# Routing of the third token group ahead of its turn, and the last group's attention sums ahead of the one before, in a fused attention and mixture-of-experts kernel

## The chip, the cores and the metric

The kernel runs on one core of one Trainium2 chip. The metric is the device time of one execution in microseconds (us). Engines are named as in the profile: PE is TensorE, DVE is VectorE, ACT is ScalarE, POOL is GpSimd, SP is SyncE, which here only starts transfers.

## The reference

`x` is 16 x 256 x 128, so 4096 tokens of 128 channels. Every token is layer-normalised to `xn`, and the result is `x + attention(xn) + experts(xn)`.

```python
q, k, v = (split_heads(xn @ W.T + b) for each of q, k, v)          # 16 heads of 8
f(t) = exp(t/sqrt(8) @ R - 0.5 * sum((t/sqrt(8))**2))               # feature map
kv = einsum('bhnd,bhne->bhde', f(k), v)                             # sums per batch of 256 tokens
z = 1 / (sum(f(q), -1) + 1e-8)
attention = einsum('bhnd,bhde,bhn->bhne', f(q), kv, z) @ Wo.T + bo  # heads joined

probs = softmax(xn @ router_w.T)                                    # 8 experts
top_w, top_idx = top_k(probs, 2); top_w /= sum(top_w) + 1e-9
experts = sum over the two: top_w * (relu(xn @ w1[e].T + b1[e]) @ w2[e].T + b2[e])   # 128 -> 512 -> 128
```

## The kernel before, in words

The tokens are cut into eight groups (g = 0 to 7) of 512, each of four tiles of 128 tokens (`GT = 4`, `NG = 8`). The numbers of groups in function calls count from 0, so the "third group" of the change is g = 2. The pieces in which x is loaded differ from groups: piece 2 holds the tiles 8 to 15, which are groups 2 and 3. Each engine has its own program, written out by hand in a fixed order; semaphores tie them together, and nothing reorders at run time.

What a group goes through before its experts can be worked on:

- DVE `moments` (mean and variance of a piece), ACT `deviation` (square root by logarithm and exponential), DVE `scales`, ACT `normed` (four normalised tiles and the float16 high part), DVE `low_part` (the rest in float16).
- PE `transposes`, ACT `transposed` (the copy to `xT`), PE `router` (logits), DVE `choose` (best two experts, semaphore took_ready), PE `positions` (counts of earlier tokens for the same expert), DVE `place` (slot_i, the destination row of each token, semaphore slots_known).
- POOL, line L288: four indirect transfers `scatter(0, g)` that write the group's tiles to their rows in `slot_dram`, and four more, `scatter(1, g)`, for the second expert of each token. Between them one small add at L295 marks the rows as second. POOL's order is scatter(0, 0), scatter(0, 1), scatter(1, 0), scatter(0, 2), scatter(1, 1) and so on to scatter(1, 7).

Attention of a group: PE `project_q`, `project_k`, `project_v`, `exponents_q`, `exponents_k` and `exponents_b` (closing both exponents); ACT `square` and `features` (the exponentials); DVE `values`; PE `sums`; DVE `key_values`; PE `numerators`; DVE `weigh` (division); PE `turn`; ACT `attended`; PE `project_out`; DVE `residual` (adds into `xin`). For g >= 2 this runs in the steps `pe_step` and `dve_step` and the loop of ACT, with the routing of group h = g + 2 woven in.

Beside it the expert weights are split into float16 high and low parts (`weights_high` on ACT, `weights_low` on DVE). When the last counts are in, DVE's `tile_counts`, `tile_order` and `tile_tables` work out which expert each of 72 expert tiles belongs to. SP waits for those tables and for all 64 scatters, and loads tiles of 128 rows from `slot_dram`; then 72 expert tiles run (`slots`, `layer1`, `layer2` on PE; `seed`, `rows`, `hidden`, `output` on ACT; `fetch_set` and `low` on DVE; a scatter to `y_dram` on POOL), and at the end both results per token are read back, weighted and added. `fetch_set(0, ...)` in `first_sets` and `residual(7)` stand in DVE's queue ahead of the wait for the first expert tile; `fetch_set(1, ...)` behind it, since it overwrites what the scatters read.

All matrix products are issued by the helper at line L902, so their rows carry that line.

Of the kernel before, what the change touches and what calls it, by code (L numbers as in the profile page):

```python
# [41 lines left out]
def build(nc, x, wq, wk, wqT, wkT, wvT, woT, bq, bk, bv, bo, R, rwT, w1T, b1, w2T, b2, out):  # L42
    T = x.shape[0] * x.shape[1]
    NJ = T // P
    GT = 4
    GN = GT * P
    NG = NJ // GT
# [15 lines left out]
    with ExitStack() as ctx:  # L63
# [328 lines left out]
        def _(ac):  # L392
# [4 lines left out]
            def deviation(q):  # L397
                ac.wait_ge(S["stats"], q + 1)
                tiles = slice(*PIECES[q])
                ac.activation(lnv[:, tiles], veps[:, tiles], ACT.Ln).then_inc(S["logs"], 1)  # L400
                ac.wait_ge(S["logs"], q + 1)
                ac.activation(rs0[:, tiles], lnv[:, tiles], ACT.Exp, scale=-0.5).then_inc(S["rs_ready"], 1)
# [65 lines left out]
            transposed(1)  # L468
            ac.wait_ge(S["consts"], at["kb_rows"])
            ac.activation(b2_rows, zeros16[:, 0:C].unsqueeze(1).to_broadcast([P, E, C]), ACT.Copy).then_inc(S["rows_clear"], 1)  # L470
            ac.wait_ge(S["bpq_ready"], 1)
            features(0)
            deviation(2)
            square(S["q_proj"], 1, q2[:, :], 0, S["q_sq"])
            normed(2)
            square(S["k_proj"], 1, k2[:, :], 1, S["k_sq"])
            transposed(2)
            normed(3)
            deviation(3)
            ac.wait_ge(S["w1_in"], 16)  # L480
# [90 lines left out]
        def _(ve):  # L571
# [214 lines left out]
            low_part(1)  # L786
            split_folded()
            split_biases()
            choose(1)
            place(1)  # L790
            moments(2, a=12)
            output_bias()
            values(0)
            scales(2)
            moments(3, b=20)
            low_part(2)
            key_values(0)
            moments(3, a=20)
            values(1)
            choose(2)  # L800
            weigh(0)
            place(2)
            low_part(3)
            scales(3)
            key_values(1)
            moments(4, b=28)
# [7 lines left out]
            def dve_step(g):  # L814
                h = g + 2
                values(g)
                weigh(g - 1)
                if h < NG:
                    choose(h)
                if h == NG:  # L820
                    tile_counts()
                if g == NG - 1:
                    tile_tables()
                    gate_exponents()
                key_values(g)
                if h < NG:
                    place(h)
                if h + 1 < NG:
                    low_part(h + 1)
                residual(g - 1)  # L830
                if g == 2:
                    scales(4)
                    weights_low(0, 2)
                if 3 <= g < NG - 1:
                    weights_low(3 * g - 7, 3 * g - 4)
                if g == NG - 2:
                    tile_order()

            for g in range(2, NG):
                dve_step(g)  # L840
            weigh(NG - 1)
            weights_low(2 * NG - 2, 2 * NG)
            ve.wait_ge(S["experts_known"], 1)
            ve.wait_ge(S["b2_in"], 32)
# [55 lines left out]
        def _(pe):  # L900
# [74 lines left out]
                for n_, (a, b) in enumerate(((WH, 0), (WH, 1), (WL, 0))):  # L975
                    mm(bank[1][:, :], a[:, PQ, :], xT[:, b, ds(g * GN, GN)], start=(n_ == 0))

            def exponents_k(g):
                if g:
                    pe.wait_ge(S["k_feat"], g)  # L980
                for j in range(GT):
                    o = bank[2][:, j * P:(j + 1) * P]
                    hi, lo = (xT[:, b, ds(g * GN + j * P, P)] for b in range(2))
                    mm(o, hi, WH[:, PK, :], start=(j == 0))
                    mm(o, hi, WL[:, PK, :])
                    mm(o, lo, WH[:, PK, :])
                    mm(o, ones16[:, :], kb_rows[:, :])
# [54 lines left out]
            def pe_step(g, exponents=True):  # L1042
                h = g + 2
                if exponents:
                    exponents_q(g)
                    exponents_k(g)
                if h < NG:
                    transposes(h)
                if h == NG:
                    totals()  # L1050
                project_v(g)
                numerators(g - 1)
                exponents_b(g)
                if g == NG - 1:
                    order_row()
                if h < NG:
                    router(h)
                if g < NG - 1:
                    project_q(g + 1)
                turn(g - 1)  # L1060
                sums(g)
                if g < NG - 1:
                    project_k(g + 1)
                project_out(g - 1)
                if h < NG:
                    positions(h)
# [13 lines left out]
            pe.wait_ge(S["folds_split"], 1)  # L1080
            exponents_q(0)
            pe.wait_ge(S["bpq_ready"], 1)
            exponents_k(0)
            positions(1)
            exponents_b(0)
            project_v(0)
            project_q(1)
            sums(0)
            project_k(1)
            exponents_q(1)  # L1090
            exponents_k(1)
            transposes(2)
            project_v(1)
            numerators(0)
            router(2)
            exponents_b(1)
            positions(2)
            project_q(2)
            sums(1)
            project_k(2)  # L1100
# [59 lines left out]
                    m = mm(o[:, :], id16[:, :], wsets[:, 0:F], start=True, stop=True)  # L1160
                m.then_inc(S["banks_set"], 1)

            numerators(NG - 1)
            set_banks(hidden_bank[:2])
            turn(NG - 1)
            project_out(NG - 1)
# [38 lines left out]
```

## Time and profile before

| | |
|---|---|
| median of 3 runs | 242.15 us (241.93 to 242.31) |
| profiled execution, its own time | 242.93 us |
| its span in the trace | 241.2 us |
| PE busy | 199.3 us (83%) |
| DVE busy | 193.5 us (80%) |
| ACT busy | 185.2 us (77%) |
| POOL busy | 149.2 us (62%) |

The span is the time from the first to the last instruction in the trace; the execution's own time holds some start and end around it. Busy shares are means over stages with different limits: the first 107 us are attention and routing, 110 to 222 us the expert tiles, the rest the final sum. In rows of the order of time the columns are start and duration in us, then engine, line, operation, output<-inputs with shapes, how many were merged, and in brackets the idle time before with what ended it.

### The profile page before, as it was taken

The page shows a single profiled execution, that of the slowest core. Times are in us where ns is not written, and L with a number is a line of the kernel's source. Part 1 is how long each engine was busy: PE and PEld are TensorE (multiplying, and loading weights), DVE is VectorE, ACT ScalarE, POOL GpSimd, SP SyncE. Part 2 cuts the span into 40 slices and gives each one's busy share as a digit, 9 for nine tenths or more (in the row PEclk, how much of TensorE's full clock was granted, in tenths as well). Part 3 has the DMA queues.
Part 4 walks back from the last instruction along what each step waited for, and adds up shares of the span by engine and source line. Part 5 has one row for each costly group of instructions (what it writes and reads, how often), then busy time and mean ns, then how long its engine had stood idle before and what let it go on. Part 6 is the DMA issues. An engine that isn't in the chain of part 4 may idle for free.

```text
span 241.2 us, 7632 instructions
## 1 busy us (share of the span) xinstructions
PE 199.3 (83%) x2766; PEld 179.6 (74%) x2766; DVE 193.5 (80%) x557; ACT 185.2 (77%) x442; POOL 149.2 (62%) x179
## 2 busy tenths in 40 slices
PE   0298889799999998846899999999999999999000
PEld 0256666678878876724799999999999999999000
DVE  2785786979769759675898888888888888887895
ACT  2573887988885653114699999999999999998960
POOL 6516747777777777740366666666666677777300
PEclk9999999999999999797999999999999999999855
DMA  5997111111111154113334343443436951411584
GB/s 138 315 420 311 46 45 39 57 48 56 47 57 48 62 153 125 45 45 71 79 105 114 102 124 100 113 114 104 113 104 173 282 163 55 126 46 51 165 254 132
DMA packets 36019, 28.62 MB, mean 119 GB/s; under 512 B 4864, under 2 KB 33552, under 8 KB 35728
## 3 DMA queue, kind: packets, MB, share of 16 engines
q1 hardware_dynamic: 30768, 18.96, 27.4%
q0 software_dynamic: 4352, 9.05, 11.0%
q8 instruction: 22, 0.36, 0.7%
q10 hardware_dynamic: 864, 0.14, 0.3%
q14 instruction: 13, 0.11, 0.1%
HBM read 15.91 MB, written 12.23 MB: 117 GB/s over the span
## 4 chain that ended last, share of the span: by engine, by line
PE 50%; POOL 23%; DVE 10%; issue 8%; DMA 4%; ACT 2%; DVEq 1%; ACTq 1%; SPq 0%; POOLq 0%
PE bank L902 45%; POOL slot_dram L288 21%; PE bank L1118 3%; DVE xin L895 2%; DVE xin L891 2%; DMA wnat<-in_wk 2%; PE bank L916 1%; DMA slot_dram<-xs,slot_i 1%; POOL xs L295 1%; DVE xT L862 1%; ACT xT L424 1%; ACTq L396 1%; DVEq L892 1%; DMA xg<-slot_dram 1%; ACT wraw L566 1%
## 5 line engine op out<-in xcount | busy, mean ns | idle before, releaser
L311 POOL DMA_INDIRECT y_dram<-xT,xg x72 | 76.0, 1056 | 43.3 <-ACT xT L536 36.6
L288 POOL DMA_INDIRECT slot_dram<-xs,slot_i x64 | 63.2, 987 | 28.8 <-issue 16.2
L862 DVE SCALAR_TENSOR_TENSOR xT<-bank,xT 128x512 f16<-128x512 f32 x72 | 49.8, 692 | 12.5 <-ACT xT L530 10.2
L902 PE MATMUL bank<-xs,xT 128*128 128x128 f16 x648 | 45.3, 219 | 1.3 <-DVE xT L862 1.2
L902 PE MATMUL bank<-xT,xs 128*128 128x128 f16 x648 | 45.6, 221 | 0.0
L530 ACT ACTIVATE xT<-bank 128x512 f16<-128x512 f32 x72 | 43.2, 600 | 0.9 <-PE bank L902 0.9
L769 DVE COPY xs<-wsets 128x2184 int16 x54 | 39.0, 723 | 3.2 <-DMA xg<-slot_dram 2.8
L902 PEld LDWEIGHTS bank<-xs,xT 128*128 128x128 f16 x648 | 38.4, 98 | 1.7 <-DVE xT L862 1.6
L902 PEld LDWEIGHTS bank<-xT,xs 128*128 128x128 f16 x648 | 39.0, 99 | 0.0
L524 ACT ACTIVATE bank<-xs 128x512 f32<-128x512 f32 x54 | 32.2, 596 | 2.1 <-DVE xs L769 2.0
L902 PE MATMUL bank<-xT 128*128 128x128 f16 x432 | 30.5, 221 | 0.0
L516 ACT ACTIVATE xT<-bank 128x256 f16<-128x256 f16 x72 | 27.2, 377 | 2.6 <-PE bank L1118 2.6
L902 PEld LDWEIGHTS bank<-xT 128*128 128x128 f16 x432 | 26.1, 99 | 0.0
L1118 PE MATMUL bank<-id,xg 128*128 128x128 f16 x144 | 19.9, 220 | 3.4 <-DMA xg<-slot_dram 3.4
L536 ACT ACTIVATE xT<-bank 128x128 f32<-128x128 f32 x72 | 20.1, 279 | 1.4 <-PE bank L902 1.3
L916 PE MATMUL bank<-id,xs 128*128 128x128 f16 x64 | 5.7, 240 | 12.2 <-POOL idle_no L281 10.8
L902 PE MATMUL bank<-xT,WH 128*128 128x512 f16 x48 | 15.5, 407 | 0.0
L902 PE MATMUL bank<-WH,xT 128*128 128x128 f16 x128 | 15.3, 225 | 0.0
L443 ACT ACTIVATE feat<-bank,bqk 128x512 f32<-128x512 f32 x16 | 11.0, 686 | 5.6 <-PE bank L902 5.5
L447 ACT ACTIVATE feat<-bank,bpq 128x512 f32<-128x512 f32 x8 | 5.5, 685 | 11.8 <-PE bank L902 11.8
L1118 PEld LDWEIGHTS bank<-id,xg 128*128 128x128 f16 x144 | 11.1, 99 | 4.5 <-DMA xg<-slot_dram 4.0
L916 PEld LDWEIGHTS bank<-id,xs 128*128 128x128 f16 x64 | 4.5, 107 | 13.2 <-POOL idle_no L281 10.7
(169 smaller groups left out, 399.7 us busy)
## 6 DMA issues: line engine op xcount, KB each, us to landing
xg<-slot_dram SPq DMA_DIRECT2D x72, 66.0 KB
wraw<-y_dram SPq DMA_DIRECT2D x16, 256.0 KB, 3.9
wraw<-in_w1T SPq DMA_DIRECT2D x1, 2048.0 KB, 10.8
wraw<-in_w2T SPq DMA_DIRECT2D x1, 2048.0 KB, 14.8
out<-xin SPq DMA_DIRECT2D x8, 256.0 KB, 2.4
xin<-in_x SPq DMA_DIRECT2D x3, 512.0 KB, 5.7
y_dram<-xT,xg POOLq DMA_INDIRECT x72
slot_dram<-xs,slot_i POOLq DMA_INDIRECT x64, 2.3
```

The costliest lines, as they stand in the source:

```text
L288: po.indirect_dma_start(out=slot_dram, out_offset=bass.IndirectOffsetOnAxis(ap=slot_i[:, k, j:j + 1], axis=0), in_=xs[:, j, :], in_offset= ...
L311: po.indirect_dma_start(out=y_dram, out_offset=bass.IndirectOffsetOnAxis(ap=xg[:, t, 2 * C:2 * C + 2].bitcast(I32), axis=0), in_=yb[:, t % ...
L443: ac.activation(dst, bank[src][:, :], ACT.Square, scale=1.0 / WS, bias=bqk[:, b:b + 1]).then_inc(done, 1)
L516: ac.activation(xgT[:, b, :, :].rearrange("p s c -> p (s c)"), bank[b][:, 0:P].bitcast(F16), ACT.Copy).then_inc(S["slots_ready"], 1)
L524: ac.activation(hidden_bank[u][:, :].rearrange("p (f n) -> p f n", f=FC), wset[u][:, WSET - 2 * FC:].bitcast(F32).unsqueeze(2).to_broadcas ...
L530: ac.activation(hh[:, u % 2, :], hidden_bank[u][:, :], ACT.Relu).then_inc(S["hh_ready"], 1)
L536: ac.activation(yb[:, u, :], bank[4 + u % 2][:, 0:C], ACT.Copy, scale=1.0 / (WS * WS)).then_inc(S["y_out"], 1)
L769: ve.tensor_copy(wset[u].bitcast(I16), wset_ints[:, ds(e, WSET)]).then_inc(S["set_ready"], 1)
L862: ve.scalar_tensor_tensor(hl[:, u % 2, :], hidden_bank[u][:, :], 0.0, hh[:, u % 2, :], ALU.max, ALU.subtract).then_inc(S["hl_ready"], 1)
L902: return pe.matmul(o, l, r, start=start, stop=stop, skip_group_check=True)
L916: last = pe.transpose(o[:, to:to + P], xs[:, g * GT + j, s * C:(s + 1) * C], id16[:, :])
L1118: m = pe.transpose(o[:, s * P:(s + 1) * P], xg[:, ds(t, 1), s * C:(s + 1) * C].rearrange("p a c -> p (a c)"), id16[:, :])
```

## The change

It moves calls in the written orders; no instruction is added or removed, apart from `exponents_k(0)` being issued in two halves with `positions(1)` between them.

For group 2: DVE computes the second half of piece 2's moments ahead of choose(1) and the scales right behind it, low_part(2) ahead of values(0), choose(2) and place(2) ahead of weigh(0). ACT normalises group 2 before the features of group 0. PE transposes group 2 ahead of sums(0), routes it ahead of the exponents of group 1, and counts positions ahead of numerators(0).

For the last group (g = 7): PE issues sums(7) before turn(6), and numerators(7) before project_out(6); DVE does key_values(7) before the tile tables and weigh(7) before the gate exponents and residual(6).

```diff
@@ ScalarE
+            deviation(2)
+            normed(2)
             ac.wait_ge(S["bpq_ready"], 1)
             features(0)
-            deviation(2)
             square(S["q_proj"], 1, q2[:, :], 0, S["q_sq"])
-            normed(2)
+            transposed(2)
             square(S["k_proj"], 1, k2[:, :], 1, S["k_sq"])
-            transposed(2)
             normed(3)
             deviation(3)
@@ VectorE
             split_biases()
+            moments(2, a=12)
             choose(1)
+            scales(2)
             place(1)
-            moments(2, a=12)
             output_bias()
+            low_part(2)
             values(0)
-            scales(2)
             moments(3, b=20)
-            low_part(2)
             key_values(0)
             moments(3, a=20)
+            choose(2)
             values(1)
-            choose(2)
-            weigh(0)
             place(2)
             low_part(3)
+            weigh(0)
             scales(3)
@@ VectorE, dve_step(g)
                 if h == NG:
                     tile_counts()
+                key_values(g)
                 if g == NG - 1:
                     tile_tables()
+                    weigh(g)
                     gate_exponents()
-                key_values(g)
@@ VectorE, behind the steps
-            weigh(NG - 1)
             weights_low(2 * NG - 2, 2 * NG)
@@ TensorE
-            def exponents_k(g):
+            def exponents_k(g, first=0, end=GT):
-                for j in range(GT):
+                for j in range(first, end):
@@ TensorE, pe_step(g)
                 exponents_b(g)
                 if g == NG - 1:
                     order_row()
+                    sums(g)
                 if h < NG:
                     router(h)
                 if g < NG - 1:
                     project_q(g + 1)
                 turn(g - 1)
-                sums(g)
                 if g < NG - 1:
+                    sums(g)
                     project_k(g + 1)
+                else:
+                    numerators(g)
                 project_out(g - 1)
@@ TensorE, the first groups
-            exponents_k(0)
+            exponents_k(0, 0, 2)
             positions(1)
+            exponents_k(0, 2)
             exponents_b(0)
             project_v(0)
             project_q(1)
+            transposes(2)
             sums(0)
             project_k(1)
+            router(2)
             exponents_q(1)
             exponents_k(1)
-            transposes(2)
             project_v(1)
+            positions(2)
             numerators(0)
-            router(2)
             exponents_b(1)
-            positions(2)
             project_q(2)
@@ TensorE, behind the steps
-            numerators(NG - 1)
             set_banks(hidden_bank[:2])
             turn(NG - 1)
```

## Rows read from the trace of the kernel before

**Rows 1.** The chain that ended last: shares of lines, then start, us, what

```profile
PE bank L902 45%; POOL slot_dram L288 21%; PE bank L1118 3%; DVE xin L895 2%; DVE xin L891 2%; DMA wnat<-in_wk 2%; PE bank L916 1%; DMA slot_dram<-xs,slot_i 1%; POOL xs L295 1%; DVE xT L862 1%; ACT xT L424 1%; ACTq L396 1%; DVEq L892 1%; DMA xg<-slot_dram 1%; ACT wraw L566 1%
...
104.91 2.50 DMA slot_dram<-xs,slot_i
...
108.55 1.83 DMA xg<-slot_dram
```

**Rows 2.** GpSimd in order of time; the last row is from the waits

```profile
23.41 0.96 POOL L288 DMA_INDIRECT slot_dram<-xs,slot_i  x1 [1.35 <-DVE slot_i L639]
...
32.49 0.96 POOL L288 DMA_INDIRECT slot_dram<-xs,slot_i  x1 [0.30 <-issue]
37.02 1.15 POOL L288 DMA_INDIRECT slot_dram<-xs,slot_i  x1 [3.58 <-DVE slot_i L639]
...
47.62 0.96 POOL L288 DMA_INDIRECT slot_dram<-xs,slot_i  x1 [0.30 <-issue]
...
POOL slot_dram L288 <- DVE slot_i L639: 10.4, 3, 5.5
```

**Rows 3.** DVE in order of time, 19 to 45 us

```profile
19.54 0.19 DVE L616 COPY lg<-bank 128x32 f32<-128x32 f32 x1 [1.25 <-PE bank L902]
...
23.05 0.86 DVE L590 BATCH_NORM_STATS2 st<-xin 128x6 f32<-128x128 f32 x4
...
26.72 0.17 DVE L604 SCALAR_TENSOR_TENSOR shift<-mv,rstd 128x8 f32<-128x8 f32 x1
...
29.26 0.69 DVE L609 TENSOR_TENSOR xs<-xn,xs 128x512 f16<-128x512 f32 x1 [1.14 <-ACT xs L416]
...
32.68 0.19 DVE L616 COPY lg<-bank 128x32 f32<-128x32 f32 x1 [0.32 <-PE bank L902]
...
34.26 0.19 DVE L626 TENSOR_TENSOR took<-picks 128x32 f16<-128x32 f32 x1
...
36.53 0.22 DVE L639 TENSOR_REDUCE slot_i<-ppick 128x8 int32<-128x64 f32 x1
...
44.12 0.22 DVE L639 TENSOR_REDUCE slot_i<-ppick 128x8 int32<-128x64 f32 x1
```

**Rows 4.** ACT in order of time: features(0), normed(2), features(1)

```profile
23.95 0.69 ACT L447 ACTIVATE feat<-bank,bpq 128x512 f32<-128x512 f32 x1 [4.04 <-PE bank L902]
...
26.92 1.65 ACT L411 ACTIVATE xn<-xin,shift,rstd 128x128 f32<-128x128 f32 x4
...
35.20 0.67 ACT L447 ACTIVATE feat<-bank,bpq 128x512 f32<-128x512 f32 x1
```

**Rows 5.** PE in order of time, 19 to 45 us

```profile
19.36 1.01 PE L902 MATMUL bank<-xT,WH 128*128 128x512 f16 x2
...
25.25 0.59 PE L902 MATMUL bank<-xT,WH 128*128 128x512 f16 x2
...
36.41 1.16 PE L902 MATMUL bank<-att,feat 128*128 128x128 f32 x8 [0.96 <-ACT feat L449]
...
44.48 0.61 PE L916 MATMUL bank<-id,xs 128*128 128x128 f16 x8 [1.05 <-DVE slot_i L639]
```

**Rows 6.** Busy us by engine in a stretch: PE, PEld, DVE, ACT, POOL; granted clock, DMA

```profile
47.00:57.00 10.00, 10.00 (x103) 8.06 (x102) 8.27 (x37) 8.84 (x18) 7.57 (x10) 1.00 0.16 50
```

**Rows 7.** One DVE subtraction and one GpSimd add, in order of time

```profile
62.86 0.68 DVE L609 TENSOR_TENSOR xs<-xn,xs 128x512 f16<-128x512 f32 x1
62.91 0.68 POOL L295 TENSOR_TENSOR xs<-xs,t_const 128x4 int32<-128x4 int32 x1
```

**Rows 8.** The last group: PE's turn(6), then DVE, in order of time

```profile
97.59 0.66 PE L1033 MATMUL bank<-id,att 128*128 128x128 f32 x4 [2.02 <-DVE att L704]
...
102.90 0.29 DVE L698 TENSOR_SCALAR zz<-bank 128x32 f32<-128x32 f32 x2 [0.29 <-PE bank L902]
...
107.45 0.69 DVE L675 TENSOR_TENSOR xin<-bank,xin 128x512 f32<-128x512 f32 x1
110.90 1.37 DVE L769 COPY xs<-wsets 128x2184 int16 x2 [2.76 <-DMA xg<-slot_dram]
```

## The prediction

> **What bounds the kernel now.** I read the chain of waits that ended last first, because busy shares cannot say where an edit of this size counts. In it [rows 1] the reader is to see three stretches: GpSimd's scatters of the routed rows (L288) carry it from 37.02 us until the last one is issued at 104.91 and lands at 107.41; SyncE then fetches the first expert tile, landed at 110.38; and from 118 us TensorE's expert tiles carry 103 us that the change does not touch. So what the change can win is what it takes out of the scatter stretch, and whatever comes after must be ready to use it.
>
> Then GpSimd's order of time [rows 2]. Its queue is fixed: first scatters of group g (four), then second scatters of group g-1 (one small add and four more). The rhythm is 0.96 us for a scatter and 0.30 of issue. There are two holes: 1.35 us of idle ahead of group 1's scatters at 23.41, and 3.58 us ahead of group 2's at 37.02, both waiting for DVE's slot_i. The wait occurs three times in all, 10.4 us (the third is the start of group 0), so after 37.02 GpSimd never waits for slots again. The hole at 37 is 3.27 us wide against the rhythm: the scatter ahead of it ends at 32.49 + 0.96 = 33.45, the next could start at 33.75.
>
> **The first part: routing of group 2.** I follow new times through the queues, with durations from [rows 3 to 5]. DVE idles 1.25 us until choose(1) at 19.54. moments(2, a=12) takes 1.57 us (23.05 to the end of veps at 24.62) and now fills that idle: it begins at about 18.2, the next operation starts 0.1 us before it has ended, and choose(1) slips 0.15 us, to about 19.7, and ends 21.7. scales(2) takes 0.77 (26.12 to 26.88) and is over at 22.4; its input, ScalarE's deviation(2), now stands behind a clearing copy that ends at 19.9, in time. TensorE: positions(1) comes two of the four column blocks of exponents_k earlier and then waits some 0.3 us for took; the remaining blocks, exponents_b(0) and all after them slip by about 0.1 us. place(1) is then held by scales(2) ahead of it and not by its counts: it starts at 22.35 and ends at 22.8 instead of 23.13, and group 1's scatters start at 23.1. **First gain: 0.31 us.**
>
> ScalarE: normed(2) goes ahead of features(0). It needs scales(2), starts at 22.45 instead of 26.92, takes 2.31 us (26.92 to 29.23) and ends at 24.8. Queued behind it is features(0), which started at 23.95: it slips 0.75 us to 24.7, its second half ends at 25.85, and sums(0) needs that. It costs nothing, since values(0), whose end sums(0) waits for too, is ready only at 26.3. low_part(2) runs at 24.8 instead of 29.26; DVE still idles a little ahead of it. transposes(2) on TensorE then comes behind project_q(1) at 26.0, the copy transposed(2) on ScalarE (1.02 us) at 26.8, and router(2) behind sums(0) and project_k(1) at 28.1. sums(0) behind the transposes slips by 0.15 us. DVE reaches choose(2) only after values(0), two halves of moments(3) and key_values(0), at 29.45: DVE's own queue sets it, about 1 us after the logits. Before it was 32.68 [rows 3]. took follows 1.77 us later (32.68 to 34.45) at 31.2, positions(2) is on TensorE at 31.3 after 0.5 us of idle there, values(1) stands ahead of place(2), and place(2) runs 32.0 to 32.5, where it ended at 36.75. With 0.28 us from slots to scatter (23.13 to 23.41) the slots are usable at 32.75. GpSimd, itself 0.31 earlier, can begin at 33.44. So the hole closes, with 0.7 us to spare. **Second gain: 3.27 us.** The scatter at 37.02 took 1.15 where its neighbours take 0.96 [rows 2]; without the long idle ahead I count the 0.19 as gained too. A bound for this is 0 below and 0.19 above.
>
> **What is late next.** Group 3's scatters stood at 47.62 and are now wanted at 44.0; place(3) ended at 44.34 [rows 3] and would, unmoved, give 44.62, which leaves 3.0 us of gain instead of 3.58. But its chain moves. normed(3) and the first weight copies on ScalarE, which kept features(1) waiting until 35.20 [rows 4], are over by 32.6, so features(1) follows its exponents at 33.6, and sums(1), which sat idle 0.96 us for it until 36.41 [rows 5], starts at about 35.2. project_k(2), turn(0), transposes(3), the copy and router(3) follow in TensorE's order, 1.2 us earlier. weigh(0), moved behind place(2), must be done for turn(0): it ends near 34.75, in time for 36.8. place(3) then ends at about 43.1, 0.6 us ahead of need. Group 4's place at about 53.3 in this trace had 4.9 us to spare and keeps over 1. transposes(4) at 44.48 waits for place(3) as well [rows 5], and from 47 us TensorE is busy 10.00 of 10 us [rows 6], so the whole attention stretch moves up by about 1.2 us.
>
> **A lock between DVE and GpSimd.** The small add between scatters normally takes 0.21 us; at 62.91 it took 0.68, and it ended 0.05 us after a DVE subtraction with two SBUF inputs that had begun at 62.86 [rows 7]. The shift changes which DVE operations such adds meet. There are eight; one more or one fewer such meeting is 0.47 us. I take 0.2 us lost, ends +0.67 and -1.0. The Trainium skill, page SBUF — State Buffer, "SBUF: two separate sides", has the port pair of the two engines as an exclusive lock held for the whole instruction, also against a DVE operation with two SBUF inputs; by that rule the row is a blocked add, the trace agrees, and if all eight adds met one the loss would be 3.3 us.
>
> **The second part: the last group.** Landing of the first tile would be at 110.38 - 3.6 = 106.8, and DVE would begin its next expert sets at 107.3 instead of 110.90. Unmoved, DVE's chain ends with fetch_set(0) at 107.51 and residual(7) at 108.14, 2.76 us before it is needed [rows 8]: it would cut the gain by 0.8 us. This is the cover that the edit has to provide. The middle's 1.2 us alone leave a margin of 0.4. Beyond that, sums(7) fills part of the 2.02 us in which TensorE idled before turn(6) at 97.59; key_values(7) then follows weigh(6) directly at 97.5, tile_tables run 97.8 to 99.7, numerators(7) stand behind turn(6) and are done at 99.2, and weigh(7) starts at 99.7 instead of 102.90. Queued behind it, gate_exponents end at 101.9, which ScalarE's exponentials need before attended(7); residual(6) ends at 102.5, two weight subtractions at 103.8, fetch_set(0) at about 105.4, residual(7) at 106.1. With the middle's shift these are 104.2 and 104.9. tile_tables end 0.3 us later than now, still 5 us before SyncE needs them. **Third gain: 0 on the path**; the tail is hidden by the scatters by about 2 us.
>
> After the fetch the same instructions run, on DVE's path, up to 118 us, and all behind is unchanged: 0.
>
> **Sum.** 0.31 + 3.27 + 0.19 - 0.2 = 3.57, so 3.6 us. The profiled execution took 242.93 us (span 241.2, 1.73 around it), which gives 239.3 and a span of 237.6. The median of the runs is 0.78 us below the profiled one: 242.15 - 3.6 = 238.55 us. A difference under 0.2%, 0.5 us, is about what a measurement of this kernel cannot tell from none.
>
> **The rivals.**
> A. The gap closes in part: place(2) or place(3) comes late by up to 1.5 us, since half a dozen queued waits were estimated. For it: choose(2) and place(2) have only 0.7 us to spare and place(3) 0.6. The gain is 1.8 to 3.1 us: 239.1 to 240.4. 17%.
> B. DVE's tail becomes the bound, if the middle does not move up and the reordered tail gains nothing: 242.15 - (3.6 - 0.8) = 239.35; one more us of delay makes it 240.4. 5%.
> C. Nothing changes: group 2's slots stay where they are, because a wait earlier in the order (the moments behind the load of x, or normed(2) behind scales(2)) eats the lead. Against it: moments(2, b=12) stands ahead of choose(0), waits for the same load and did not hold it up. 242.15. 3%.
> D. Slower, by one mechanism: TensorE stays at its lower level. Pairs of 512-column matmuls took 1.01 us at 19.36 (1.2 GHz by 427 ns a matmul) and 0.59 at 25.25 (2.4 GHz), though the column of the granted clock reads 1.00 in both [rows 5]; the change puts a new idle of 0.3 us into the busy stretch ahead of that rise. If the rise came only after the next 6 us of matmul work, that work would take 6 us more, and place(3) would come up to 6 us later than the 43.1 expected. It decides from place(3) = 47.34 on, 4.2 us later than expected: there GpSimd starts group 3 as late as now. At 49.1 the kernel is at 242.15 + 1.8 = 243.9. The Trainium skill, TensorE: Matmul & The Clock Gate, "What's actually happening", has the array at half rate when it has idled and at full rate when it has been busy; by that rule this rival needs the short idle to postpone the rise. 5%.
> E. More than expected: the adds that met DVE operations meet none, and scatters stretched above their usual 0.96 (37.02 is one of nine) come out shorter: 4.0 to 4.5 us, 237.65 to 238.15. 5%.
> The forecast itself, a gain of 3.1 to 4.0 us, has 65%: 238.15 to 239.05 is its own range.
>
> **How the numbers follow.** 238.55 is the likeliest. From 237.9 to 240.2 lie the forecast, most of A and B and half of E, some 85% by the list, taken as 80% for the small margins. Faster: 65 + 17 + 5 + 5 = 92%; same, C: 3%; slower, D: 5%.
>
> **What would show it.** Right: GpSimd's idle before group 2's scatters gone, those at 33.2 to 33.6; group 1's at 23.1; group 3's directly behind, at 44.0; the last scatter issued at 101.1 to 101.6; DVE waiting for the first tile, not the tile for DVE; sums(1) at 35.2. The argument is wrong if GpSimd waits for slot_i ahead of group 2 or 3, if the 512-column pairs still take 1.01 us past 26 us, or if more adds are stretched to 0.68.

## The result: 0.6% faster, less than half of the forecast

The changed kernel took 240.59 us (median of 6; 240.16 to 241.49) against 242.23 us for the kernel before (median of 6): a ratio of 0.9939, 95% interval 0.9917 to 0.9961. That is 1.64 us less, where 3.6 were forecast; 240.59 lies above the range of 237.9 to 240.2. Two later comparisons of the same pair gave 0.9933 (0.9903 to 0.9963; 242.03 to 240.09 us) and 0.9926 (0.9903 to 0.9949; 242.77 to 240.90 us), so 1.6 to 1.9 us.

The profiled execution took 240.23 us with a span of 238.5, against 242.93 and 241.2 before: 2.7 us between the two traces, though only 1.6 between the medians. That difference is part of the story.

GpSimd in order of time in the changed kernel, and its wait for slots (us in total, times, the longest); the rows answer to those of [rows 2]:

```profile
23.18 0.96 POOL L288 DMA_INDIRECT slot_dram<-xs,slot_i  x1 [1.12 <-DVE slot_i L639]
...
33.51 0.96 POOL L288 DMA_INDIRECT slot_dram<-xs,slot_i  x1 [0.30 <-issue]
...
43.84 0.96 POOL L288 DMA_INDIRECT slot_dram<-xs,slot_i  x1 [0.30 <-issue]
...
POOL slot_dram L288 <- DVE slot_i L639: 7.1, 2, 6.0
```

The hole ahead of group 2 is gone: its scatters follow the ones before at the usual 0.30 us, at 33.51 instead of 37.02, and group 3's start at 43.84 instead of 47.62. DVE in order of time, for [rows 3] and [rows 8]:

```profile
29.39 0.18 DVE L616 COPY lg<-bank 128x32 f32<-128x32 f32 x1
...
32.23 0.22 DVE L639 TENSOR_REDUCE slot_i<-ppick 128x8 int32<-128x64 f32 x1
...
42.82 0.22 DVE L639 TENSOR_REDUCE slot_i<-ppick 128x8 int32<-128x64 f32 x1
...
104.03 0.69 DVE L675 TENSOR_TENSOR xin<-bank,xin 128x512 f32<-128x512 f32 x1
107.98 1.37 DVE L769 COPY xs<-wsets 128x2184 int16 x2 [3.26 <-DMA xg<-slot_dram]
```

choose(2) starts at 29.39 (29.45 forecast), place(2) ends at 32.45 (32.5), place(3) at 43.04 (43.1), and DVE waits 3.26 us for the first expert tile. TensorE, for [rows 5]: sums(1) no longer waits for the features. The 512-column pair at 19.36 is the one of [rows 5].

```profile
19.36 1.01 PE L902 MATMUL bank<-xT,WH 128*128 128x512 f16 x2
...
35.07 1.16 PE L902 MATMUL bank<-att,feat 128*128 128x128 f32 x8
```

The chain that ended last, for [rows 1], with the last scatter from its issue to its landing and the load of an expert tile:

```profile
101.70 2.82 DMA slot_dram<-xs,slot_i
105.66 1.80 DMA xg<-slot_dram
```

Along this pair of traces the lead is 3.51 us at group 2, 3.78 at group 3, 3.21 at the issue of the last scatter, 2.92 where DVE begins its next expert sets and 2.7 at the end. Three things are to be explained: the lead lost after group 3, the medians that lie closer than the traces, and whether each part of the change did its share.

### The profile page after: what moved, and what is told of

Same layout as the page of the kernel before. It is cut to its first block, busy times and chain, and to the rows that moved or that the text cites. A ratio compares the mean times of both kernels' runs of the same rounds, so it can differ in the third digit from the quotient of the medians.

```text
span 238.5 us, 7632 instructions
## 1 busy us (share of the span) xinstructions
PE 197.5 (83%) x2766; PEld 177.6 (74%) x2766; DVE 193.3 (81%) x557; ACT 185.4 (78%) x442; POOL 149.4 (63%) x179
## 4 chain that ended last, share of the span: by engine, by line
PE 45%; POOL 27%; DVE 11%; issue 10%; ACT 2%; DMA 2%; DVEq 1%; SPq 0%; POOLq 0%
PE bank L902 42%; POOL slot_dram L288 25%; PE bank L1122 3%; DVE xin L895 2%; DVE xin L891 2%; DMA slot_dram<-xs,slot_i 1%; DVE xT L862 1%; DVEq L892 1%; DMA xg<-slot_dram 1%; POOL xs L295 1%; ACT xn L411 1%; DVE xs L609 1%; ACT wraw L566 1%; DVE st L590 1%; ACT xT L424 0%
## 5 line engine op out<-in xcount | busy, mean ns | idle before, releaser
L288 POOL DMA_INDIRECT slot_dram<-xs,slot_i x64 | 64.4, 1007 | 25.8 <-issue 16.5
L769 DVE COPY xs<-wsets 128x2184 int16 x54 | 39.2, 727 | 3.7 <-DMA xg<-slot_dram 3.3
L411 ACT ACTIVATE xn<-xin,shift,rstd 128x128 f32<-128x128 f32 x32 | 13.1, 484 | 3.0 <-DVE shift L604 3.0
```

The source lines that it names most:

```text
L288: po.indirect_dma_start(out=slot_dram, out_offset=bass.IndirectOffsetOnAxis(ap=slot_i[:, k, j:j + 1], axis=0), in_=xs[:, j, :], in_offset= ...
L411: last = ac.activation(xn[:, b, i, :], xin[:, j, :], ACT.Identity, scale=rstd[:, j:j + 1], bias=shift[:, j:j + 1])
L769: ve.tensor_copy(wset[u].bitcast(I16), wset_ints[:, ds(e, WSET)]).then_inc(S["set_ready"], 1)
```

## The experiments

Each was timed beside the kernel before, several together on one chip; the ratio (with its 95% interval) and the medians of that comparison are given. The single execution `before_t2` has a trace and no comparison.

**The change once more, and its two parts.** No edit; then the routing of group 2 without the last group's order; then the last group's order alone.

> The changed kernel a second time, unchanged, for a second trace and more times. The lock theory (GpSimd's scatters are held while DVE runs an operation with two inputs, above all the weight subtractions at L685) expects the same: no wait for slot_i ahead of groups 2 and 3, three to five scatters of 1.4 to 1.5 us, and in each of these an L685 or a two-input operation that ends 0.23 us before the scatter does. Time 240.0 to 241.2 us, 1.0 to 2.2 us under the kernel before. The rival, that the missing microsecond comes from TensorE's clock after the longer wait for the first tile, expects the difference between executions in the stretch from 107 to 118 us and not in the scatters.

Measured: 240.09 against 242.03 us, 0.9933 (0.9903 to 0.9963), as expected in time. Three scatters were long (1.49, 1.50 and 1.35 us), and each ended 0.22 or 0.23 us after an L685.

> Only the routing of group 2 is moved; the last group stays in its old order. If the scatters and not the tail set the end, the tail's chain is done at about 106.8 us (108.14 less the 1.3 us by which the middle moved up), while the first tile lands at 107.5: the time is that of the changed kernel within 0.4 us. If the second part carries gain of its own, it is over 0.5 us slower than the changed kernel.

Measured: 239.39 against 242.03 us, ratio 0.9894 (0.9862 to 0.9927). Not level with the whole change but 0.7 us faster (the two intervals overlap from 0.9903 to 0.9927). Both theories missed this.

> Only the last group's order is moved. GpSimd's hole of 3.6 us ahead of group 2 stays, the scatters end at 106 us as in the kernel before, and the tail only waits longer for the first tile: same as the kernel before within 0.5 us. The rival, that a shorter tail changes which DVE operations meet the last scatters, expects up to 0.5 us either way.

Measured: 242.09 against 242.03 us, 0.9993 (0.9967 to 1.0020). By itself it changes nothing, as expected. Its trace, however, has group 2's scatters at 35.67 us and not at 37.02, in a program that is the same as the kernel before up to 94 us.

**The kernel before, again.** No edit.

> The kernel before, unchanged, for a second trace. Theory: the execution profiled before the prediction was one in which TensorE rose from 1.2 to 2.4 GHz late (its 512-column pair took 1.01 us at 19.36), and most executions rise earlier, as the one with only the last group's order moved did (0.59 us at 19.01, the same program up to there). Then GpSimd starts group 2 at about 35.7 us instead of 37.02, with the last scatter at about 103.5 and a span near 240.2. The rival, that the 1.3 us in that run came from the moved order or from the scatters, expects 37.0 again.

> The kernel before once more, for its trace. Clock theory: either TensorE's pair at 19 us takes 0.59 and group 2's scatters start at 35.5 to 35.7 with a time of 241.6 to 242.1, or it takes 1.01 and they start at 37.0 with a time near 242.9; nothing between goes with the wrong one. The rival, that the start of group 2 does not follow the pair, is shown by any other pairing.

TensorE's 512-column pair and GpSimd's scatters of groups 1 and 2, in order of time, in the second trace of the kernel before:

```profile
18.96 0.59 PE L902 MATMUL bank<-xT,WH 128*128 128x512 f16 x2
...
22.38 0.96 POOL L288 DMA_INDIRECT slot_dram<-xs,slot_i  x1 [0.30 <-issue]
...
35.56 1.15 POOL L288 DMA_INDIRECT slot_dram<-xs,slot_i  x1 [3.15 <-DVE slot_i L639]
```

And in the third:

```profile
19.33 0.59 PE L902 MATMUL bank<-xT,WH 128*128 128x512 f16 x2
...
22.45 0.96 POOL L288 DMA_INDIRECT slot_dram<-xs,slot_i  x1 [0.39 <-DVE slot_i L639]
...
36.03 1.16 POOL L288 DMA_INDIRECT slot_dram<-xs,slot_i  x1 [3.56 <-DVE slot_i L639]
```

Where the pair takes 0.59 us (2.4 GHz) instead of the 1.01 of [rows 5] (1.2 GHz), group 1's scatters need not wait until 23.41, and group 2's start 1.0 to 1.5 us earlier than in [rows 2]. Those executions took 241.78 and 242.00 us, spans 240.0 and 240.2; the one profiled first took 242.93 and is the only one of five with the pair at 1.01 among the programs that match the kernel before in that stretch (37.02 against 35.52, 35.56, 35.67 and 36.03 in the others). The expectation that nothing lies between 35.7 and 37.0 was wrong; 36.03 does. The pairing of a fast pair with an early group 2 held each time.

In the changed kernel it makes no difference to the start of these two groups. The changed kernel with the gates and the tile counts moved (below) had the fast pair, and its group 1 still starts at 23.20:

```profile
18.94 0.59 PE L903 MATMUL bank<-xT,WH 128*128 128x512 f16 x2
...
23.20 0.96 POOL L288 DMA_INDIRECT slot_dram<-xs,slot_i  x1 [1.12 <-DVE slot_i L639]
```

moments(2) ahead of choose(1) and scales(2) ahead of place(1) hold the slots there. In 14 traces with the new routing group 1 starts at 23.05 to 23.22 and group 2 at 33.37 to 33.60. So in executions with the early rise group 1 comes 0.8 us later than before, and group 2 only 2.0 to 2.5 us sooner (35.56 or 36.03 less 33.51), not 3.5.

From group 3 on the new order is not untouched. In three of the 13 traces of the new routing without extra matmuls the pair was fast, TensorE then waited 1.05 to 1.11 us for DVE's took, and the granted clock read 0.50 at 22 to 24 us (1.2 GHz). The third trace of the changed kernel is one:

```profile
19.27 0.59 PE L902 MATMUL bank<-xT,WH 128*128 128x512 f16 x2
...
21.63 0.21 PE L902 MATMUL bank<-took,before 128*128 128x32 f16 x1 [1.11 <-DVE took L626]
...
42.52 0.69 DVE L609 TENSOR_TENSOR xs<-xn,xs 128x512 f16<-128x512 f32 x1
42.60 1.44 POOL L288 DMA_INDIRECT slot_dram<-xs,slot_i  x1 [0.30 <-issue]
44.34 0.96 POOL L288 DMA_INDIRECT slot_dram<-xs,slot_i  x1 [0.30 <-issue]
```

The shifted work puts a DVE subtraction onto the scatter at 42.6, and group 3 starts at 44.34, in the other two at 44.61 and 44.63; in the other eleven traces it is 43.70 to 43.93. With two more fast pairs TensorE waited 1.45 and 1.46 us and the clock stayed at 1.00, so the wait alone does not decide.

**TensorE kept busy from the start.** 60 matmuls ahead of its first transposes, in both kernels:

```diff
+            for _ in range(60):
+                mm(bank[0][:, 0:P], id16[:, :], before[:, :], start=True, stop=True)
             pe.wait_ge(S["rw_ready"], 1)
             transposes(0)
```

> The kernel before, with 60 matmuls of 128 columns into an unused bank ahead of TensorE's first transposes, where it idles until 10.7 us, so that it is at 2.4 GHz from its first real work in every execution. Clock theory: the executions that rose late (group 2's scatters at 37.0 us) are gone and all look like the early ones or better: the 512-column pair at about 18 takes 0.59 us, group 2's scatters start at 35.6 or sooner, median 240.8 to 241.7. The rival, that the spread among executions has another source, expects group 2 at 35.5 to 37 and no change of the median beyond 0.3 us.

> The changed kernel with the same 60 matmuls ahead. Its scatters run back to back from group 1 on, so an earlier clock can win only what it takes off the start of groups 0 and 1: group 0's first scatter 0.5 to 1.0 us sooner than 17.08, group 1's as much sooner than 23.2. By the clock theory the gap between this one and the kernel before with the same matmuls is what the change is worth with the clock held equal: about 2.0 us less what DVE's lock takes, 1.2 to 2.2 us, and not 3.6.

Measured: 242.36 against 242.22 us (1.0007; 0.9983 to 1.0031), and 241.04 against 242.22 (0.9945; 0.9915 to 0.9976), so 1.3 us between the two. As a way to hold the clock it failed: the pairs at 13.5 us took 0.6 us, but those at 18.8 and 19.2 took 1.01 again, after waits of TensorE in between. In the kernel before the granted clock read 0.51 at 18 to 19 us and 0.50 at 19 to 21. Group 0's scatters came only 0.14 us sooner, group 2 at 36.22 and 33.37. These are the numbers that the rival of the first expectation named (35.5 to 37, no change of the median), and 36.22 with a pair at 1.01 lies between the two kinds of execution. Since the clock was not held, the pair of runs decides neither way.

**DVE's lock on the scatters.** The 16 subtractions at L685 replaced, in both kernels:

```diff
-                    ve.scalar_tensor_tensor(lo, raw[:, ds(e * F, F)], WS, hi, ALU.mult, ALU.subtract).then_inc(S["w_lo"], 1)
+                    ve.memset(lo, 0.0).then_inc(S["w_lo"], 1)
```

> The kernel before, with each of the 16 weight subtractions at L685 replaced by a write of zeros into the low half: the low halves of the expert weights are left out. By the lock theory the scatters that L685 held (0.20, 0.06, 0.17, 0.14, 0.11, 0.21 and an add of 0.19 in the profiled execution) go back to 0.96 us; those behind L609 and L755 stay. About 1.0 us faster than the kernel before, if TensorE's attention chain does not take over.

> The changed kernel, with each of the 16 weight subtractions at L685 replaced by a write of zeros: the low halves of the expert weights are left out. By the lock theory the scatters of 1.4 to 1.5 us vanish (2.0 to 2.4 us in the changed kernel's two traces), the last scatter is issued near 99.3 and the time is 1.5 to 2.2 us under the changed kernel's, 238.0 to 238.8. The rival, that these scatters are long because of their own transfers or the queue, expects them to stay and the time within 0.5 us of the changed kernel.

Measured: 241.05 (0.9959; 0.9940 to 0.9977) and 239.09 (0.9876; 0.9846 to 0.9906), both against 242.29 us. The first gain, 1.2 us, is near the 1.0 expected; the second version came out above its 238.0 to 238.8. The write of zeros is also shorter than the subtraction (0.55 us for two where those took 1.28), so the times hold a little more than the lock; the lengths of the scatters show the lock itself. DVE and GpSimd in order of time in the changed kernel, unedited:

```profile
81.42 1.89 DVE L685 SCALAR_TENSOR_TENSOR wsets<-wraw,wsets 128x512 f16<-128x512 f32 x3
82.65 1.50 POOL L288 DMA_INDIRECT slot_dram<-xs,slot_i  x1 [0.30 <-issue]
...
101.07 1.28 DVE L685 SCALAR_TENSOR_TENSOR wsets<-wraw,wsets 128x512 f16<-128x512 f32 x2
...
101.70 1.49 POOL L288 DMA_INDIRECT slot_dram<-xs,slot_i  x1 [0.30 <-issue]
103.29 0.73 DVE L769 COPY xT<-wsets 128x2184 int16 x1 [0.93 <-DVE wsets L685]
```

The subtractions end at 83.31 and 102.35, the scatters at 84.15 and 103.19, 0.84 us later each time; the stretched ones at 63.39, 73.05 and 90.76 end 0.23 us after theirs (64.87 after 64.64, 74.55 after 74.32, 91.94 after 91.71). With the subtractions gone the last scatters of the two kernels are these, the kernel before first:

```profile
102.22 1.45 POOL L288 DMA_INDIRECT slot_dram<-xs,slot_i  x1 [0.30 <-issue]
```

```profile
100.03 1.08 POOL L288 DMA_INDIRECT slot_dram<-xs,slot_i  x1 [0.30 <-issue]
```

The first still takes 1.45 us: it ends 0.83 us after the set copy L769 (102.11 to 102.84). From group 2's first scatter to the last issue the two kernels take 66.70 us (35.52 to 102.22) and 66.53 (33.50 to 100.03). With the subtractions it is 67.89, 68.01 and 67.89 in the three traces of the kernel before and 68.19, 67.63 and 68.50 in those of the changed one. So they hold the scatters by 1.2 to 1.3 us in the kernel before and 1.1 to 2.0 in the changed one (one trace each without them), and the change makes of it 0.6 more to 0.4 less from one execution to the next. That is a cost of both, not what ate the gain: with it removed the change is worth 1.96 us (241.05 to 239.09), about as with it, though both intervals are some 0.4 to 0.7 us wide to either side.

**The tail.** The last two subtractions moved behind residual(7) in the changed kernel; and, in another version, into group 6's step together with the gates ahead of the wait.

```diff
+            residual(NG - 1)
             weights_low(2 * NG - 2, 2 * NG)
             ...
             first_sets()
-            residual(NG - 1)
```

> The changed kernel with the last two weight subtractions (L685) behind residual(7) instead of ahead of it, so that they run at about 104.7 to 106.0 us, when the last scatter (issued at 101.7) is over. If its meeting with them is what the second part of the change costs, that scatter takes 0.96 us, unless the set copy of first_sets meets it, and the first tile lands 0.5 us sooner; DVE's copy for the first tile is then done at 107.7, about as the tile arrives, which may give back 0.2. Time 239.4 to 240.0 us. The rival, that the second part costs by something else, expects the changed kernel's 240.1 to 240.9.

The last scatter in the routing alone, then in this version:

```profile
101.60 0.96 POOL L288 DMA_INDIRECT slot_dram<-xs,slot_i  x1 [0.30 <-issue]
101.82 1.28 DVE L685 SCALAR_TENSOR_TENSOR wsets<-wraw,wsets 128x512 f16<-128x512 f32 x2
```

```profile
101.70 0.96 POOL L288 DMA_INDIRECT slot_dram<-xs,slot_i  x1 [0.30 <-issue]
...
104.63 1.28 DVE L685 SCALAR_TENSOR_TENSOR wsets<-wraw,wsets 128x512 f16<-128x512 f32 x2
```

Measured: 239.94 against 242.22 us, 0.9914 (0.9885 to 0.9942), within the expectation but not told apart from the changed kernel by its interval. With the last scatter at 0.96 us DVE's next sets begin at 107.50 instead of 107.98. In the routing alone the tail is later, the subtraction begins 0.22 us after the scatter has, and it is not stretched. The second part of the change pulls these subtractions 0.75 us forward, right onto the last scatter (1.49, 1.35 and 1.02 us in the changed kernel's three traces).

> The changed kernel a third time. Whichever way the pair at 19 us comes out, group 1's scatters start at 23.2 and group 2's at 33.5; time 240.0 to 240.6. If the second part of the change is worth nothing or costs, it is not faster than the routing alone.

> Only the routing of group 2 moved, a second time. If the second part costs by putting a weight subtraction on the last scatter (1.35 to 1.49 us in the traces with it, 0.96 in the one without), this is 0.3 to 0.7 us faster than the changed kernel on the same chip; if the first comparison was chance, they agree within 0.2 us.

Measured: 240.90 (0.9926; 0.9903 to 0.9949) and 239.75 us (0.9884; 0.9852 to 0.9917), both against 242.77. The first is above its expected 240.0 to 240.6, with the fast pair and groups 1 and 2 at 23.17 and 33.50 as expected. Again the routing alone is faster, by 1.15 us and so by more than the 0.3 to 0.7 expected; its interval and that of the whole change overlap only at the edge (0.9903 to 0.9917). The last scatter explains at most 0.5 us of that (by the traces: 0.53, 0.39 and 0.06 us over 0.96 in the changed kernel's three); the rest is open. TensorE's idle ahead of the first tile does not go with it: 3.51, 2.94 and 1.80 us in the changed kernel, 2.20 and 2.19 in the routing alone.

A candidate that was not separated is TensorE's clock. Each execution's mean granted clock is on record. With the last group's order alone it is 0.940 to 0.951 in all 12 executions, where the kernel before has 0.953 to 0.962 in all but one of 104. In the changed kernel 11 of 29 executions lie below 0.949, with a median of 241.1 us against 240.2 for the others; in the routing alone it is one of 12. In the version with the subtractions behind residual(7), seven executions at 0.963 or 0.964 took 239.4 to 240.0 us and four at 0.939 to 0.944 took 241.2 to 241.9. So the last group's order goes with a lower clock, and the lower clock with slow executions more often than not. That the clock is what costs the time is not shown: the last group's order alone is as fast as the kernel before, and the third trace of the changed kernel had 0.938 and took 239.84 us.

**The gates ahead of the wait.** First with the tile counts and both register loads:

```diff
+            gates()
+            tiles_needed()
+            e = load_experts(0)
+            following = load_experts(1)
             ve.wait_ge(rows_in[0], 16)
-            e = load_experts(0)
             fetch_set(1, 1, e[2], wait_used=False)
             fetch_set(2, 2, e[3], wait_used=False)
-            gates()
             low(0, 0)
-            tiles_needed()
-            e = four_tiles(0, load_experts(1), first=True)
+            e = four_tiles(0, following, first=True)
```

> The changed kernel, with the gate arithmetic, the counts of needed tiles and both register loads put ahead of DVE's wait for the first expert tile instead of behind it. DVE idles 3.3 us there, and they take about 2.0, 1.3 and twice 0.5 us. If DVE's own work sets the stretch from the landing to the steady rhythm of the expert tiles, that rhythm starts 2 to 3 us sooner and the time is 237.5 to 238.8 us. The rival, that TensorE's lower clock at the start of the expert tiles sets this stretch, expects under 1 us of gain.

Measured: 241.32 us (0.9976; 0.9954 to 0.9997), slower than the changed kernel's 240.09 on that chip (the intervals overlap from 0.9954 to 0.9963); both theories expected a gain. DVE, in order of time:

```profile
105.06 0.69 DVE L675 TENSOR_TENSOR xin<-bank,xin 128x512 f32<-128x512 f32 x1 [1.14 <-PE bank L903]
...
110.08 1.37 DVE L769 COPY xs<-wsets 128x2184 int16 x2 [0.95 <-issue]
```

The work does not fit: into 3.3 us of idle went 2.1 + 1.3 + 0.95 us, and it began 1.0 us late (residual(7) at 105.06 for 104.03, behind TensorE), so the tile, on TensorE from 107.40, waits for DVE. The two are not separated from TensorE's clock: it was granted at 0.50 from 102 to 108 us in this trace and at 1.00 in the changed kernel's. Then only the gates and one register load:

> The changed kernel, with the gate arithmetic (2.1 us) and the register load for the first expert tiles ahead of DVE's wait for the first tile; the counts of needed tiles stay behind it. Moving both made the tile wait for DVE: its sets began at 110.08 with the tile landed at 107.5. This one fits into the 3.3 us that DVE idles there. low(0, 0) then follows ScalarE's hidden(0) instead of the gates, 0.5 to 0.8 us sooner, and the register load saves 0.5 on the first sets: 239.0 to 239.7 us if DVE sets that stretch; within 0.3 us of the changed kernel if TensorE's lower clock there does.

> The changed kernel with the gate arithmetic ahead of DVE's wait for the first tile, a second time: 239.0 to 239.5 us, 0.6 to 1.0 us faster than the changed kernel on the same chip, since DVE's path from the landed tile to low(0, 0) is shorter by 0.8 us.

Measured: 239.24 us (0.9867; 0.9846 to 0.9888; four executions) and 239.80 (0.9880; 0.9848 to 0.9913), the first as expected, the second above its range but 1.1 us under the changed kernel on the same chip. DVE in the first:

```profile
107.70 1.37 DVE L769 COPY xs<-wsets 128x2184 int16 x2 [1.10 <-DMA xg<-slot_dram]
110.67 0.69 DVE L862 SCALAR_TENSOR_TENSOR xT<-bank,xT 128x512 f16<-128x512 f32 x1 [1.60 <-ACT xT L530]
```

low(0, 0) starts 0.7 us sooner than at 111.38 and now waits for ScalarE.

> The changed kernel with the gate arithmetic ahead of DVE's wait and the last two weight subtractions (L685) moved from the tail into the step of group 6, where three others stand. By the lock theory the last scatter, stretched to 1.49 us by one of them (it ended 0.84 us after the subtraction did), takes 0.96 unless another two-input operation meets it; landing 0.5 us sooner than with the gates moved alone: 238.6 to 239.2 us. The rival: the two more subtractions in group 6's step stretch another scatter instead, and the time stays at 239.2.

> The routing of group 2 moved, the last group in its old order, and the gate arithmetic ahead of DVE's wait. In the run with only the routing moved DVE had 1.95 us of idle before the first tile, in which the register load and 2.1 us of gates do not quite fit: DVE is up to 0.6 us late for the tile, but the last scatter is not stretched. If the second part of the change is worth anything, it is here: this one is 0 to 0.5 us slower than the changed kernel with the gates moved (239.24).

> The routing of group 2 alone, with the gate arithmetic ahead of DVE's wait for the first tile, a second time: 238.9 to 239.6 us, the fastest of all versions, or level with the routing alone (239.4 to 239.75) if DVE being 0.7 us late for the tile takes back what the gates give.

Measured: 240.34 (0.9928; 0.9913 to 0.9944); 239.37 (0.9900; 0.9867 to 0.9933) and 239.80 (0.9895; 0.9862 to 0.9927). The first missed its expectation of 238.6 to 239.2 and the rival's 239.2. With the subtractions sooner the last scatter met the set copy L769 (1.17 us) and an add at 92 us met the five subtractions (0.40 for 0.21), and DVE came late for the tile (108.68, where TensorE had it from 107.47) since residual(7) had waited 2.47 us for TensorE. The routing alone with the gates (its second comparison just above the expected range) is level with the routing alone: DVE reaches the tile late (107.99 and 108.89 us, where TensorE had it from 106.41 and 107.73). Fastest are the routing alone and the versions with the gates alone moved, all at 0.987 to 0.990. They beat the kernel before, their medians lie under the changed kernel's 0.993 to 0.994 (single intervals touch it), and they are not told apart.

## Why the prediction was wrong

**The mechanism and nearly every time of the first part came out.** Group 1's scatters at 23.18 (23.1 forecast), normed(2) at 22.55 (22.45), low_part(2) at 24.97 (24.8), group 2 at 33.51 (33.44), sums(1) at 35.07 (35.2), group 3 at 43.84 (44.0), fetch_set(0) done at 104.02 (104.2), residual(7) at 104.72 (104.9).

**Two steps failed, and they share the miss about equally.** The routing alone gained 2.64 and 3.02 us in its two comparisons, where 3.6 was forecast; the last group's order then took 0.70 and 1.15 us back.

**The first is "The hole at 37 is 3.27 us wide against the rhythm", together with the line that takes the whole 3.6 from the median.** The hole is that of one execution, in which TensorE rose late, and the prediction had the row that shows it: the pair at 1.01 us. It also had the sign, since it notes that the profiled execution lay 0.78 us above the median, and subtracted the same 3.6 from both. In the executions that rise earlier group 2 starts at 35.5 to 36.0 us in the kernel before, and there the first gain of 0.31 is a loss of 0.7 to 0.8 and the two together give 2.0 to 2.5 us, not 3.58. The start of groups 1 and 2 in the new order does not depend on the rise, in the old one it does, so the change wins most where the kernel before was slowest. That this is the cause rests on three traces of the kernel before and two more of programs equal to it there, of which a single one is late; the attempt to hold the clock failed. Nothing ahead of the pair is moved, so the 13 traces of the new routing without extra matmuls can be counted too: eight have it at 1.01 us. That makes nine late of 18, so the late rise is no rarity. With half of each kind the mean lead at group 2 would be some 2.8 to 3.0 us (an estimate from 3.5 and 2.0 to 2.5), which is near the routing alone but not the 1.6 to 1.9 of the whole change.

**The second is "Third gain: 0 on the path".** "The tail is hidden by the scatters" is true for DVE's idle time, 3.26 us, but the second part costs 0.7 and 1.15 us. Up to 0.5 of it is what its operations do to GpSimd's last scatter; the cause of the rest stays open. The cover of 0.8 us that the second part was to give was not needed: in the routing alone DVE still waits 1.95 us for the tile.

**The term for the lock, 0.2 us, counted only the adds.** None of the adds was stretched to 0.68 in the first trace of the changed kernel; scatters were, up to 1.50. The 0.19 us at 37.02 did come back, but not for the reason given, the long idle ahead: the scatter of [rows 2] at 23.41 took 0.96 after 1.35 us of idle, and that at 37.02 ended 0.83 us after the subtraction L609 at 36.66, which it no longer meets. Between the two first traces the lock takes 0.3 us up to the last issue, 0.32 on its landing (2.82 for 2.50) and 0.2 on a set copy that took 0.95 for 0.73 beside a scatter: the step from 3.5 to 2.7.

**Of the rivals**, A came nearest, but 240.59 lies above its 239.1 to 240.4, and its mechanism (late slots) did not happen in this trace. In two others GpSimd waited 0.35 us at 33.6, 0.05 us more than the rhythm: the margin of 0.7 us was really thin. B, C and E did not occur. D happened in a milder form in three of 13 traces: after a wait of TensorE the granted clock fell to 0.50, and group 3 came 0.4 to 0.9 us later than in the other traces, not 4.2.

## What to carry to other kernels

Before taking a gap from a trace, ask whether this execution is a typical one, and which stretch makes it slower than the median; if that stretch feeds the gap, the median gains less than the trace. Time the parts of a change one by one: here one part took back about a third of what the other won. An edit that costs nothing in idle time can still cost on another engine: look at which instructions it slides next to the last item of the chain. And when work is moved in front of a wait, add it up against the whole idle including what delays its start.

## What the runs showed of the hardware

- The point at which TensorE goes from 1.2 to 2.4 GHz differs between executions of one program: the 512-column pair at 19 us takes 0.59 us in some and 1.01 in others, and in the kernel before group 2 is routed 1.0 to 1.5 us sooner with the first. The column of the granted clock reads 1.00 in both, though it shows later falls (0.50 at 22 to 24 us in three traces). The Trainium skill, TensorE: Matmul & The Clock Gate, "What's actually happening", has this point vary from run to run; the traces agree.
- A scatter of 0.96 us that meets a DVE operation with two SBUF inputs (L685, L609) or the SBUF copy L769 took up to 1.50 us. It ended 0.23 or 0.83 us after an L685 or L609 and 0.12 or 0.83 us after the copy, to within 0.03; one that began 0.22 us ahead of an L685 was not stretched. The Trainium skill, SBUF — State Buffer, "Who interferes with whom", has DVE operations with two SBUF inputs contend with GpSimd instructions that read SBUF; these scatters read their offsets there (`slot_i`), and for L685 and L609 the traces agree. The copy has one input and held scatters all the same.
- In the second trace of the routing alone (240.27 us, the slowest of its six executions) one scatter of a finished tile took 6.09 us to land, in the chain that ended last; the median of the 72 is 2.5 us. This may be one source of the spread that no order of the first part touches.

```profile
180.56 6.09 DMA y_dram<-xT,xg
```
